# Reordering the attention bodies: image 0's values after its scores, later layer norm steps, four more unread products

## The edit

In body 1 (`bs` = 0) the values of image 0 are projected after its first half of scores; before, they were projected in body 0. ScalarE copies them early in body 1, after the square root of the layer norm of chunks 1 to 3, which was the last step of ScalarE in body 0. The statistics of chunk 2 move ahead of the bodies; the inverse roots and the normalisation of chunk 1 move behind the queries and behind the fourth unit of `biased`. Body 1 gets four more unread products, two before and two after the first transposes. In every body `turned(1)` comes ahead of `project_v`, `turned(2)` ahead of `sums(1)`, `attend(2)` ahead of `output(1)`, and on VectorE `biased(5)` ahead of `divided(1)`.

```diff
@@ -573,6 +573,20 @@
                         wait(act, on_done, 2 * bo + f - 1)
                         act.activation(weighted[:, f * P:(f + 1) * P], p_o[f], ACT.Copy).then_inc(weighted_done, 1)
 
+                def values(b, k):
+
+                    if b is None:
+                        return
+                    act.wait_ge(v_ready, b + 1)
+                    if is_turn(b, 0) or is_turn(b, 1):
+                        act.wait_ge(s_init, 2 * b + 2)
+                    wait(act, pv_done, UNITS * (b - 1))
+                    for g in range(GROUPS):
+                        last = act.activation(
+                            vaug[k][:, :, HG * g:HG * g + HG, HD * g:HD * g + HD],
+                            p_v[:, :, HG * HD * g:HG * HD * (g + 1)].rearrange("p j (n d) -> p j n d", n=HG), ACT.Copy)
+                    last.then_inc(v_done, 1)
+
                 def keys():
 
                     if bp is not None:
@@ -581,6 +595,9 @@
                         act.activation(kc[p][:, :], p_qk[0:C, IMG:2 * IMG], ACT.Copy).then_inc(k_done, 1)
 
                 weigh(0)
+                if is_turn(bs, 0):
+                    root(1, CHUNKS, CHUNKS)
+                    values(bs, 1 - p)
                 if is_turn(bp, 3) or is_turn(bp, 4):
                     gained(bp - 1, s_lt, V_LN1G, V_LN1B, s_lte)
                 exp(bo, 4)
@@ -596,20 +613,10 @@
                 exp(bs, 1)
                 if is_turn(bs, B - 1):
                     root(0, CHUNKS - 1, 2 * CHUNKS - 1)
-                if bp is not None:
-                    act.wait_ge(v_ready, bp + 1)
-                    if is_turn(bp, 0) or is_turn(bp, 1):
-                        act.wait_ge(s_init, 2 * bp + 2)
-                    wait(act, pv_done, UNITS * (bp - 1))
-                    for g in range(GROUPS):
-                        last = act.activation(
-                            vaug[p][:, :, HG * g:HG * g + HG, HD * g:HD * g + HD],
-                            p_v[:, :, HG * HD * g:HG * HD * (g + 1)].rearrange("p j (n d) -> p j n d", n=HG), ACT.Copy)
-                    last.then_inc(v_done, 1)
+                if not is_turn(bp, 0):
+                    values(bp, p)
                 exp(bs, 2)
                 exp(bs, 3)
-                if is_turn(bp, 0):
-                    root(1, CHUNKS, CHUNKS)
                 if is_turn(bp, 1):
                     gained(1, s_lt, V_LN1G, V_LN1B, s_lte)
 
@@ -869,14 +876,14 @@
                                        xT[:, bp * IMG:(bp + 1) * IMG], start=True, stop=True)
                     mm.then_inc(qk_ready, 1)
 
-                def project_v():
-                    if bp is None:
+                def project_v(b):
+                    if b is None:
                         return
-                    pe.wait_ge(q_done, bp + 1)
+                    pe.wait_ge(q_done, b + 1)
                     if bo is not None:
                         pe.wait_ge(x2_done, 2 * bo + 1)
                     for j, r0 in enumerate(WINDOWS):
-                        mm = pe.matmul(p_v[:, j, 0:C], xT[:, bp * IMG + r0 * W:bp * IMG + r0 * W + P], wval_sb[0:C + 1, :],
+                        mm = pe.matmul(p_v[:, j, 0:C], xT[:, b * IMG + r0 * W:b * IMG + r0 * W + P], wval_sb[0:C + 1, :],
                                        start=True, stop=True)
                     mm.then_inc(v_ready, 1)
 
@@ -947,6 +954,8 @@
 
                 ln2 = is_turn(bo, B - 1)
                 scores(0)
+                if is_turn(bs, 0):
+                    project_v(bs)
                 if is_turn(bp, 3) or is_turn(bp, 4):
                     pe.wait_ge(v_done, bp)
                     transposes(bp - 1, V_LN1G, s_lt, s_lte, s_ln)
@@ -961,6 +970,8 @@
                 project()
                 if is_turn(bp, 0):
                     keep_clock(3)
+                if is_turn(bs, 0):
+                    keep_clock(2, p_t[1])
                 attend(bo, 4, p)
                 if ln2:
                     for c in range(1, CHUNKS - 1):
@@ -968,14 +979,17 @@
                 turned(bs, 0)
                 output(0)
                 attend(bo, 5, p)
+                if is_turn(bs, 0):
+                    keep_clock(2, p_t[1])
                 scores(1)
+                turned(bs, 1)
                 if ln2:
                     keep_clock(1)
-                project_v()
-                turned(bs, 1)
+                if not is_turn(bp, 0):
+                    project_v(bp)
                 attend(bs, 0, 1 - p)
+                turned(bs, 2)
                 sums(1)
-                turned(bs, 2)
                 attend(bs, 1, 1 - p)
                 turned(bs, 3)
                 if is_turn(bp, 1):
@@ -983,8 +997,8 @@
                     transposes(1, V_LN1G, s_lt, s_lte, s_ln)
                 if ln2:
                     keep_clock(3)
+                attend(bs, 2, 1 - p)
                 output(1)
-                attend(bs, 2, 1 - p)
 
             images(body)
 
@@ -1216,6 +1230,7 @@
             summed_up(3)
             dve.wait_ge(s_x1, CHUNKS)
             statistics(1, x1)
+            statistics(2, x1)
 
             def body(bp, bs, bo, p):
                 def biased(u):
@@ -1262,17 +1277,15 @@
                     dve.wait_ge(s_bias, 16)
                 ln2 = is_turn(bs, B - 1)
                 biased(0)
-                if is_turn(bp, 1):
-                    inverse_roots(1, CHUNKS, 2)
                 biased(1)
                 divided(0)
                 if ln2:
                     statistics(0, x_sb)
                     statistics(1, x_sb)
                 biased(2)
+                queries()
                 if is_turn(bp, 1):
-                    normed(1, x1, s_ln)
-                queries()
+                    inverse_roots(1, CHUNKS, 2)
                 if is_turn(bp, 2) or is_turn(bp, 3):
                     normed(bp, x1, s_ln)
                 if is_turn(bo, 0) or is_turn(bo, 1):
@@ -1281,14 +1294,15 @@
                 if ln2:
                     statistics(2, x_sb)
                 if is_turn(bp, 0):
-                    statistics(2, x1)
                     statistics(3, x1)
                 biased(3)
+                if is_turn(bp, 1):
+                    normed(1, x1, s_ln)
                 biased(4)
+                biased(5)
                 divided(1)
                 if ln2:
                     inverse_roots(0, CHUNKS - 1, 3)
-                biased(5)
                 residual(1)
                 if ln2:
                     normed(0, x_sb, s_l2)
```

## The computation

```python
def layer(x):                                     # x: 8 x 16 x 16 x 96
    y = layer_norm(x, ln1_g, ln1_b)
    q, kk, v = split(y @ w_qkv + b_qkv)           # 12 heads of 8, q scaled
    scores = einsum('bnhwd,bnhwkd->bnhwk', q, gather(kk)) + bias   # 49 neighbours
    attn = softmax(scores)
    out = einsum('bnhwk,bnhwkd->bnhwd', attn, gather(v))
    x = x + (out @ w_proj + b_proj)
    y = layer_norm(x, ln2_g, ln2_b)
    return x + gelu(y @ w1 + b1) @ w2 + b2
```

## Where the time went without the edit

| | before |
|---|---|
| median of 3 executions | 235.64 us (235.12 to 237.52) |
| the profiled execution, its own time | 235.49 us |
| its span, first to last instruction | 233.7 us |
| mean granted TensorE clock | 0.941 of full speed |
| busy: TensorE matmul, VectorE, ScalarE, GpSimd | 195.9, 141.3, 97.0, 72.9 us |
| chain that ended last | TensorE 63%, VectorE 20%, ScalarE 6% |
| one `biased` tile (L1229), one reciprocal (L1250) | 285 ns, 954 ns |
| one pass of an unread product (L641) | 597 ns, pipelined |
| one exponential (L567) | 596 ns |

### Its profile

The page is one execution under the profiler, slowest core; times in us unless marked ns, Lnnn a source line. Parts: engine busy times, 40 slices in busy tenths (PEclk is TensorE's granted clock), DMA queues, the critical chain, the costliest instruction groups (busy, mean ns, idle before and its releaser), DMA issues.

```text
span 233.7 us, 6368 instructions
## 1 busy us (share of the span) xinstructions
PE 195.9 (84%) x2552; PEld 157.2 (67%) x2552; DVE 141.3 (60%) x647; ACT 97.0 (42%) x192; POOL 72.9 (31%) x77
## 2 busy tenths in 40 slices
PE   0268999979978984997896998979897868999994
PEld 0167887967758653886785876767676657646774
DVE  1576715642499679357576776859676788643001
ACT  2435597326350122251452434344443409438430
POOL 6050292000000014365554453645364515501000
PEclk9999999999997996599599999999999967999999
DMA  6639200000000000000000000000000000000112
GB/s 164 160 83 361 101 0 1 3 0 0 3 0 0 3 0 1 3 3 0 3 3 1 4 3 3 4 3 4 3 0 4 3 3 0 4 0 0 36 34 67
DMA packets 7183, 6.24 MB, mean 27 GB/s; under 512 B 4641, under 2 KB 6914, under 8 KB 7026
## 3 DMA queue, kind: packets, MB, share of 16 engines
q1 hardware_dynamic: 5586, 4.57, 6.8%
q10 hardware_dynamic: 1344, 0.77, 1.4%
q0 software_dynamic: 224, 0.49, 0.7%
HBM read 5.05 MB, written 0.79 MB: 25 GB/s over the span
## 4 chain that ended last, share of the span: by engine, by line
PE 63%; DVE 20%; ACT 6%; issue 5%; DMA 3%; SPq 1%; DVEq 0%; ACTq 0%
PE bank L907 7%; DVE shown L1229 7%; PE pair L879 6%; PE bank L894 5%; PE bank L997 5%; PE bank L1007 5%; PE bank L641 4%; PE bank L923 4%; DMA x<-in_x 3%; PE bank L735 3%; DVE qm L1241 2%; DVE den L1250 2%; PE bank L706 2%; PE pair L735 2%; ACT vaug L605 2%
## 5 line engine op out<-in xcount | busy, mean ns | idle before, releaser
L419 POOL TENSOR_TENSOR shown<-shown,nm 128x512 f32<-128x512 f32 x48 | 49.8, 1042 | 108.4 <-DVE nm L1229 108.0
L1229 DVE CUSTOM_DVE_ANT_0 shown<-bank,bias_sb 128x128 f32<-128x128 f32 x192 | 43.7, 285 | 25.2 <-PE bank L907 12.8
L567 ACT ACTIVATE prob<-bank 128x512 f32<-128x512 f32 x48 | 28.5, 596 | 58.9 <-PE bank L907 58.9
L907 PE MATMUL bank<-cst,shown 128*128 128x128 f32 x192 | 34.0, 304 | 1.2 <-POOL shown L419 1.2
L907 PEld LDWEIGHTS bank<-cst,shown 128*128 128x128 f32 x192 | 23.5, 154 | 4.3 <-POOL shown L419 1.6
L894 PE MATMUL bank<-kc,qm 32*128 32x128 f32 x384 | 20.8, 305 | 4.4 <-DVE nm L1229 3.9
L923 PE MATMUL bank<-prob,vaug 128*32 128x32 f32 (+1 forms) x1152 | 22.8, 217 | 0.6 <-ACT prob L567 0.6
L923 PEld LDWEIGHTS bank<-prob,vaug 128*32 128x32 f32 x1152 | 16.1, 118 | 10.1 <-issue 5.1
L894 PEld LDWEIGHTS bank<-kc,qm 32*128 32x128 f32 x384 | 17.7, 206 | 6.0 <-DVE nm L1229 4.3
L1250 DVE RECIPROCAL den<-pair 128x128 f32<-128x128 f32 x16 | 15.3, 954 | 7.0 <-PE pair L938 7.0
L879 PE MATMUL pair<-wval_sb,xT 97*128 97x96 f32 x96 | 13.7, 297 | 3.6 <-DVE x_sb L1259 2.7
(11 more groups left out here) (141 smaller groups left out, 329.9 us busy)
## 6 DMA issues: line engine op xcount, KB each, us to landing
bias_sb<-in_bias SPq DMA_DIRECT2D x1, 1536.0 KB, 9.0
x<-in_x SPq DMA_DIRECT2D x4, 192.0 KB, 5.1
x_sb<-in_x SPq DMA_DIRECT2D x4, 192.0 KB, 4.4
out<-x SPq DMA_DIRECT2D x4, 192.0 KB, 2.1
vaug<-in_lw ACTq DMA_DIRECT2D x1, 384.0 KB, 6.1
w_sb<-in_w POOLq DMA_DIRECT2D x2, 144.0 KB, 5.8
vaug<-in_ow ACTq DMA_DIRECT2D x1, 192.0 KB, 7.0
ob_sb<-in_obs SPq DMA_DIRECT2D x1, 192.0 KB, 8.0
```

What stands on the lines that cost most here:

```text
L419: nc.gpsimd.tensor_tensor(shown[u % 3][:, :, :], shown[u % 3][:, :, :], nm[u % 3][:, :].unsqueeze(2).to_broadcast([P, HALF, P]), ALU.subtr ...
L567: act.activation(prob[u % 3][:, :, :, :].rearrange("p h i q -> p (h i q)"), p_t[u % 2][:, :], ACT.Exp).then_inc(p_done, 1)
L907: mm = pe.transpose(p_t[u % 2][:, h * P:(h + 1) * P], shown[u % 3][:, h, :], ident)
L1229: last = nc.vector.tensor_tensor_reduce(shown[u % 3][:, h, :], p_s[u % 3][:, h * P:(h + 1) * P], bias_sb[:, g, f * HALF + h, :], 1.0, LEAS ...
```

## Timing with the edit

Change in run time: -3.9%.

| | before | after |
|---|---|---|
| median (executions) | 235.42 us (4) | 226.84 us (4; 225.95 to 227.34) |
| ratio after / before | | 0.9613, 95% interval 0.9548 to 0.9678 |
| the profiled execution, its span | 235.49, 233.7 us | 227.34, 225.5 us |
| mean granted TensorE clock | 0.941 | 0.977 |

What follows compares the result with a forecast made beforehand. Where the change acts, TensorE was taken to bound the kernel, with short waits for VectorE and the copy of the values. Gains of 2.5 + 2 + 2 + 0.3 = 6.8 us gave 228.8 us, range 226.0 to 232.5.

Steps and rivals of the forecast that it cites:

- All bodies: All bodies: turned(1) ahead of the values lets ScalarE copy sooner, turned(2) fills the rest; 2 + 2 + 0.3 us.
- four middle bodies: Middle bodies: the next scores come 0.5 us sooner in each; the four give 2 us.
- bodies 2 and 3: Bodies 2 and 3, where normalisation delays the values: about 1 us gained in each.
- body 2's clock: Body 2, partly at clock 0.55: if that goes too, up to 2 us more, of which 0.3 is counted.
- moving `turned(2)` ahead of the sums: All bodies, before the second sums: turned(2) fills what turned(1) leaves of TensorE's 1.07 us wait for the copied values.
- a wait of 0.61 us for the division: End of each body: output(1) waits for a division that stands behind biased(5); about 0.6 us comes back.
- The ramp: Body 1: roots behind the queries and four unread products hold the clock; image 1's first scores near 98.7, not 101.15; 2.5 us.
- The step that failed: Ramp: four unread products (eight passes, some 3.5 us) help hold TensorE's clock, together with the roots behind the queries.
- The forecast's way to a slower kernel: Body 1: clock falls anyway, eight added passes cost some 7 us; about 238.5 us; slower by over 1% 0.04.
- The last bodies: Last bodies of the kernel: gain put at zero.

## Looking back

### Why the prediction was right in sign and range, and where its steps failed

The forecast was 228.8 us (226.0 to 232.5); measured were 226.84, 0.9613 of the time before (interval 0.9548 to 0.9678). In what follows, body k is the stage of the pipeline that makes the scores of image k-1; the ramp's body 1 is counted from the projection of image 0's queries and keys to image 1's first scores, each later body from one image's first scores to the next image's.

**The main cause** is one swap: in every body the second transposes (`turned(1)`) now stand ahead of the values' products (`project_v`). Done alone on the kernel before, it brought 235.59 to 228.94 us (medians on the same chip; the ratio is 0.9695, interval 0.9620 to 0.9771). From image 1's first scores to image 7's, bodies 2 to 7, the swap alone gained 6.61 us, the whole change 6.34, and the changed kernel with this one swap undone only 1.53; that kernel took 233.47 us in its one execution. The swap works in two ways. First, the products have to wait for the residual on VectorE, and the transposes do not: in body 2 TensorE stood 1.18 us there before and 0.59 us after, and its clock, which fell to 0.55 in the stretch from 110 to 114 us, stays at 1.00. With the swap undone the wait is 1.18 us and the clock 0.50 again. Second, ScalarE copies the values behind the second exponential, which waits for these transposes; with the transposes early the copy begins 1.5 us after the start of the products and not 2.5. The sums that wait for the copy stood 1.07 us before; with the swap alone they stand 0.58 us, and with the third transposes (`turned(2)`) ahead of them too, as in the whole change, no wait is left. The Trainium skill's page "PSUM — Partial Sum Buffer", section "Engine vs sequencer instructions", says that ScalarE's queue is strictly first in, first out. The trace agrees: in a middle body of the kernel before, the values' products were over at 164.90 us (163.35 and 1.55), but ScalarE, idle for 2.99 us ahead of the exponential, began the copy behind it only at 165.87.

**All bodies: the mechanism held, its sizes were too small, and one step was idle.** The forecast was 0.5 us for each of four middle bodies (4 to 7), 1 us each for bodies 2 and 3, and 0.3 us for body 2's clock. Measured: 2.73 us for the four, 1.20 for body 3 and 2.41 for body 2. The most mis-sized term is body 2's clock: body 3, whose waits before were 0.91 us for the residual and 1.07 us ahead of the sums but at full clock throughout, gained 1.20, so about 1.2 us of body 2's gain is the clock (an estimate from that difference). The forecast also held that moving `turned(2)` ahead of the sums fills the rest of the wait. It does fill it, but the reordered end of the body brings a wait of 0.61 us for the division. The two cancel: with the swap of `turned(1)` alone a middle body takes 12.07 us, with the whole order 12.11. That wait was forecast at 0.6, but the durations named for it (four tiles of 285 ns and a reciprocal of 954 ns) add up to 2.1 us, so that it came out so close is in part luck.

**The ramp: nearly right in size, wrong in its reason.** The forecast had the clock held by the inverse roots behind the queries together with four unread products, and 2.5 us gained. The clock did hold (1.00 from 86 to 102 us; 0.50 from 90 to 98 before), and the gain in body 1 was 3.52 us. But without the four products the clock holds as well, and the kernel takes 224.84 us: the products delay the second half of image 0's scores by 3.45 us (12.10 to 8.65 us behind the first projection) and image 1's first scores by 2.44 us. The step that failed is the one that counted them among the causes of the full clock. With them in place, moving the roots back changes nothing (17.83 us to image 1's first scores either way, 227.31 us in all). The second half of image 0's scores was forecast 12.2 us behind the projection and came at 12.10; the miss of 1 us lies behind it: 6.7 us were forecast from there to image 1's first scores, and 5.73 were measured.

**What held the ramp's clock instead?** The reordering holds it without the products, but which of its parts is not settled. With the roots back in their old place and no products, the profiled execution lost the clock after waits of 0.96 and 0.72 us, while other executions of the same kernel were 3 to 7 us faster. So with the values behind the first scores alone, the clock can fall and need not. Nor is the moment of the fall fixed: with the ramp as before and the swap alone, the wait ahead of the second half of the scores was 1.80 us as before, but these scores ran at full clock (1.17 us, where before they took 2.08), and the 0.50 came in the stretch from 94 to 98 us.

The Trainium skill's page "TensorE: Matmul & The Clock Gate", section "What's actually happening", says that the array's clock is either full or half, by how busy the engine has been of late. The trace agrees: the stretches show 1.00 or 0.50, that is 2.4 or 1.2 GHz, or a mean of the two, and the falls follow waits.

**The forecast's way to a slower kernel did not come.** It had the clock fall in body 1 in spite of the four unread products, at a cost of some 7 us. In the changed kernel the clock was 1.00 there. **The last bodies**, put at zero, gave 0.13 us.

**What the sum left out.** In the profiled execution the first layer, which the change does not touch, took 1.79 us longer, with the clock at 0.65 from 48 to 52 us. The bodies and the end together gained 9.99 us against 6.8 forecast; the span gained 8.2. So the total came nearer to the forecast than its terms did, by a loss that the sum did not hold, and that is luck.

### What to carry to other kernels

When an engine waits for something that another engine will finish late, put work that is already released ahead of the wait, above all work that a third engine needs before it can do the copy that comes next: here one such swap brought some 3% by itself. Follow the queue of the third engine too; a copy stands behind whatever that engine does first. Before adding unread products to hold TensorE's clock, run the kernel without them: once the waits are filled with real work they may only stand in the way, as here for 2 us.

### What was not expected of the hardware

- A wait of 1.18 us in body 2 was followed by a clock of 0.50 to 0.55 in two kernels, and one of 0.59 or 0.60 us in the same place by 1.00. In the changed kernel the swap that shortens this wait makes the difference of 15.70 to 13.00 us in body 2. But waits of 0.91 and 1.07 us in body 3 of the kernel before left the clock at 1.00, so the length of a wait does not decide it alone.
- The same code at the same place can run at either clock: the first layer was at 1.00 from 48 to 52 us in the profile before and at 0.65 in the profile after, and the bodies began 1.8 us later. In the eight profiled kernels image 0 is projected between 79.80 and 82.28 us.
